# Group-norm deviations ahead of the last normalisation, and three splits of ScalarE moved, in a two-layer attention kernel

### Which function is being tuned?

```python
x = x + attention(group_norm(x, G=32, eps=1e-5))     # 12 heads of 64, S = 1024 tokens
# attention(v):
q, k, v = split(v @ Wqkv + b)                         # C = 768
scores  = scale * q @ k.T + rel_h[..., :, None] + rel_w[..., None, :]
out     = softmax(scores) @ v
return out @ Wproj + bproj
```

### Which lines change?

`deviations(n)` is called before `normalise_pair(lb, 5)`, and `variances_in(n)` before `attn_low(lb, 5)`. In the last pair the splits of attention tiles 0 to 3 are made at steps 10, 12, 14 and 14 in place of 8, 10, 12 and 14, on ScalarE and VectorE alike, and ScalarE splits weight chunk `QKV_CHUNKS + 1` after the fifth attention tile in place of before the last head's output is copied.

```diff
+ATTN_AT = {10: (0,), 12: (1,), 14: (2, 3)}
...
 # scalar: pair
-                    if last_pair and t in (8, 10, 12, 14):
-                        c = t // 2 - 4
+                    for c in ATTN_AT.get(t, ()) if last_pair else ():
 
                         act.wait_ge(sc_done, 2 * STEPS * g + STEPS + (0, 0, 6, 8)[c])
                         act.wait_ge(an_ready, PAIRS * lb + c + 2)
                         attn_high(c)
-                    if last_pair and t == 14:
-                        act.wait_ge(sc_done, 2 * STEPS * (g + 1))
-                        w_high(lb, QKV_CHUNKS + 1)
...
 # scalar: after the pairs
                 attn_high(4)
+                w_high(lb, QKV_CHUNKS + 1)
                 act.wait_ge(an_ready, PAIRS * (lb + 1) + 1)
                 attn_high(5)
...
 # vector: pair
-                    if last_pair and t in (8, 10, 12, 14):
-                        attn_low(lb, t // 2 - 4)
+                    for c in ATTN_AT.get(t, ()) if last_pair else ():
+                        attn_low(lb, c)
...
 # vector: after the pairs
                 means_out(n)
+                deviations(n)
                 normalise_pair(lb, PAIRS - 1)
+                variances_in(n)
                 attn_low(lb, 5)
-                deviations(n)
-                variances_in(n)
```

### What does the profiler show before the change?

How to read it: one execution, slowest core, us unless ns; L and a number is a source line. 1 busy time by engine, 2 the same in 40 slices (tenths; PEclk the granted TensorE clock), 3 DMA queues, 4 the chain that set the end, 5 groups by cost and what they waited for, 6 DMA issues and landing times.

```text
span 4067.3 us, 58749 instructions
## 1 busy us (share of the span) xinstructions
PE 3936.0 (97%) x18916; PEld 3026.3 (74%) x18916; DVE 2766.3 (68%) x2813; ACT 2081.9 (51%) x2248; POOL 367.0 (9%) x119
## 2 busy tenths in 40 slices
PE   7999999999999999999999999999999999999998
PEld 5966689666896668866688666886678866788666
DVE  5388843887438874488744886548864588645886
ACT  2267622776227763277522775337752377523674
POOL 2100021000210011100111001110011100111001
PEclk9999999999999999999999999999999999999999
DMA  7567556665566655766557675567655676566665
GB/s 267 220 204 209 178 213 236 204 202 169 213 251 198 192 169 213 259 200 200 167 217 255 195 210 177 211 240 212 187 190 220 232 201 188 194 227 230 190 194 188
DMA packets 294412, 846.34 MB, mean 208 GB/s; under 512 B 67112, under 2 KB 143272, under 8 KB 272112
## 3 DMA queue, kind: packets, MB, share of 16 engines
q1 hardware_dynamic: 275712, 841.12, 63.0%
q10 hardware_dynamic: 18432, 1.60, 0.3%
HBM read 626.29 MB, written 235.14 MB: 212 GB/s over the span
## 4 chain that ended last, share of the span: by engine, by line
PE 65%; issue 9%; DVE 8%; ACT 7%; DMA 6%; SPq 2%; ACTq 2%; POOL 0%; DVEq 0%; POOLq 0%
PE ps L523 12%; PE ps L525 12%; PE ps L524 12%; ACT R L769 5%; PE ps L552 5%; PE ps L571 5%; PE ps L573 4%; PE ps L592 4%; DMA R<-r_scratch 4%; PE ps L650 4%; PE ps L587 4%; PE ps L586 4%; DVE R L931 4%; ACTq L777 2%; DVE nmax L911 1%
## 5 line engine op out<-in xcount | busy, mean ns | idle before, releaser
L931 DVE TENSOR_TENSOR R<-p,R 128x1024 fp32r<-128x1024 f32 x768 | 951.9, 1240 | 245.5 <-ACT R L769 219.6
L766 ACT ACTIVATE p<-ps 128x1024 f32<-128x1024 f32 x768 | 790.2, 1029 | 554.8 <-PE ps L573 414.3
L911 DVE TENSOR_REDUCE nmax<-ps 128x1 f32<-128x1024 f32 x768 | 937.7, 1221 | 145.1 <-PE ps L552 139.6
L523 PE MATMUL ps<-R 128*128 128x512 f32 (+1 forms) x2880 | 1006.3, 349 | 18.8 <-DVE R L1007 8.6
L525 PE MATMUL ps<-R 128*128 128x512 f32 (+1 forms) x2880 | 1002.1, 348 | 0.0
L524 PE MATMUL ps<-R 128*128 128x512 f32 (+1 forms) x2880 | 1001.8, 348 | 0.0
L769 ACT ACTIVATE R<-ps 128x1024 fp32r<-128x1024 f32 x768 | 786.5, 1024 | 0.0
L1131 POOL TENSOR_TENSOR R<-wraw,R 128x1536 fp32r<-128x1536 f32 x97 | 360.0, 3711 | 3554.5 <-ACT R L757 3554.5
L523 PEld LDWEIGHTS ps<-R 128*128 128x128 f32 x2880 | 547.3, 190 | 96.5 <-DVE R L1007 10.9
L586 PE MATMUL ps<-R,V 128*65 128x512 f32 x1536 | 604.3, 393 | 10.8 <-ACT attn L757 8.6
L587 PE MATMUL ps<-R,V 128*64 128x512 f32 x1536 | 604.6, 394 | 0.0
(11 more groups left out here) (53 smaller groups left out, 2132.0 us busy)
## 6 DMA issues: line engine op xcount, KB each, us to landing
R<-q_scratch SPq DMA_DIRECT2D x96, 1024.0 KB, 6.8
R<-r_scratch SPq DMA_DIRECT2D x576, 128.0 KB, 5.3
wraw<-in_wqkv SPq DMA_DIRECT2D x75, 768.0 KB, 6.4
q_scratch<-R SPq DMA_DIRECT2D x48, 1024.0 KB, 4.7
k_scratch<-R SPq DMA_DIRECT2D x48, 1024.0 KB, 4.0
r_scratch<-R SPq DMA_DIRECT2D x48, 1024.0 KB, 5.1
R<-k_scratch SPq DMA_DIRECT2D x192, 256.0 KB, 4.2
R<-k_scratch SPq DMA_DIRECT2D x96, 512.0 KB, 5.7
```

Source lines behind the costliest of these rows:

```text
L523: pe.matmul(out, a[0], b[0], start=first, stop=False)
L766: act.activation(p32[:, u % 2, :], D(u % 2), ACT.Exp, scale=SCALE).then_inc(probs_ready, 1)
L911: dve.tensor_reduce(nmax[:, e, j:j + 1], D(1) if spare and j % 2 else D(2), AX_X, ALU.max, negate=True).then_inc(max_taken, 1)
L931: dve.tensor_tensor(Pl[u % PROBS], p32[:, u % 2, :], Ph[u % PROBS], ALU.subtract).then_inc(lo_ready, 1)
```

### What were the times without the change?

| | |
|---|---|
| profiled execution | 4069.25 us, span 4067.3 us, mean granted clock 0.996 |
| TensorE busy | 3936.0 us (97%) |
| VectorE busy | 2766.3 us (68%) |
| ScalarE busy | 2081.9 us (51%) |
| GpSimd busy | 367.0 us (9%) |
| first boundary: end of pairs to end of m=2, k=4 | about 484 to 508 us |
| channel means reduced (L981) | starts 497.65 us, 0.16 us |
| weight chunk of 128x1536 split by ScalarE (L757) | starts 483.00 us, 1.57 us |
| resid load | issued 495.41 us, 11.4 us to landing (median of its kind) |

### Did it help?

Change in run time: -0.63%.

The changed kernel takes 4043.43 us (median of 4 runs, 4041.80 to 4049.47) against 4069.90 us (4 runs, 4065.34 to 4074.83): a ratio of 0.9937, 95% interval 0.9921 to 0.9953. That is 26.5 us less.

What follows compares the result with a forecast made beforehand. TensorE is busy 97% of the span, so only its waits or slow clock can give time. Wait and low clock both go, 8 x (2.15 + 1.7) = 31 us, with 4040 us expected, range 4033 to 4062.

Steps and rivals of the forecast that it cites:

- The main cause: At image boundaries TensorE waits for the deviations' reduce before tile m=2's third step; 17.2 us, 2.15 us per boundary, goes.
- The chain and its new times: First boundary: reduce ends near 499.6, TensorE wants it about 501; sixth tile ready near 503.4, asked for at about 505.
- The clock's term: Behind each boundary's wait, TensorE gets 0.74 then 0.58 of its clock for about 4.8 us; 1.7 us more, eight times.
- That the clock falls because TensorE stands still: At image boundaries the low clock follows TensorE's wait, against 1.00 before it, and goes with the wait.
- The moved splits: Attention splits end before TensorE reads them; the chunk's split moves some 3.9 us later, its GpSimd part covering the first statistics.
- The way to a slower result: GpSimd holds statistics and reciprocals: means about 2.7 us late, TensorE waits, clock falls, about 4079 us; 0.04 for slower.
- A residual load that lands late: At tile m=3, a residual load landing near 507 may give back a little of the gain.

### Why was the prediction right in its mechanism and too large in one term?

- **The main cause.** In each of eight image boundaries TensorE stood 1.7 to 2.5 us, 17.2 us in all, for a small reduce of VectorE. That reduce stood, in program order, behind a normalisation which waited for a round trip of the softmax sums through DRAM, though it needed nothing from it. With VectorE's order changed alone (the deviations in front of the normalisation, every split left in its place), that wait was gone and the kernel took 22.4 us less; the whole change took 26.5 us less in one timing and 24.2 us in another. With VectorE's order untouched and the sum asked for one step later in TensorE's loop, it took 20.5 us less.
- **The chain and its new times: right.** The prediction put the end of the reduce near 499.6 us, the start of the normalisation about 0.6 us later, the sixth tile near 503.4 us. The trace shows 499.3, 0.45 and 503.1 us, and TensorE waits for none of them.
- **The clock's term: its size was wrong.** The prediction added a wait of 2.15 us and a low clock of 1.7 us in each boundary, 8 x (2.15 + 1.7) = 31 us. The 1.7 us were right for one fall of the granted clock, but taken from the first boundary and multiplied by eight. The trace of before has the fall in four boundaries (0.72 of the clock over 6 us) and 1.00 in the other four. With that count the sum is 17.2 + 6.8 = 24.0 us; 24.2 and 26.5 us were measured. The interval of the ratio, 19 to 32 us less, holds 24, 26.5 and 31 us alike, so it is the trace and not the time that shows the size of this term, and that the time came out only 3 us above the forecast of 4040 us does not confirm it. The count is that of one execution: over 27 further executions of the kernel before, the mean granted clock ranged from 0.995 to 0.998. Of the fourteen timed last, the two at 0.995 took 4070.7 and 4072.4 us and the three at 0.998 took 4053.9 to 4056.9 us.
- **That the clock falls because TensorE stands still: right, and now shown.** With eight useless matmuls put into the wait the clock stayed full in all eight boundaries and the kernel took 5.6 us less (ratio 0.9986, 0.9976 to 0.9995), although the useful work resumed at nearly the same time. The wait makes a fall possible and not certain: four boundaries in eight had none. In a fall the matmuls of 128x512 start every 0.43 us, at full clock every 0.23 us, the clock's two levels of 1.2 and 2.4 GHz. The Trainium skill, "TensorE: Matmul & The Clock Gate", section "Part 1: The HAM clock gate (the "warmup" mystery)", says that the gate goes by how busy TensorE was recently and that the same kernel differs from run to run in it; these runs agree (a fall in four of eight like boundaries of one execution, and the spread of 0.995 to 0.998 over the executions above).
- **The moved splits: right that they are off the path.** With the splits moved alone and VectorE's order as before, the kernel measured a ratio of 1.0003 (0.9994 to 1.0013), although VectorE's fifth split takes 1.28 us in place of 2.73 once they are moved. GpSimd's part of the moved chunk starts 3.5 us later, where 3.9 us were forecast. Whether the splits add something on top of the new order stays open.
- **The way to a slower result did not come about.** It had GpSimd's weight split hold the statistics and the reciprocals as it had held the fifth split. With GpSimd's split running beside them, the first two statistics took 1.28 us (1.27 without it) and the reciprocals 0.25 us (0.23). Its price of about 4079 us does not follow from its own terms either: a wait of 2.7 us in place of 2.15 us in eight boundaries, with the same falls of the clock, is 4.4 us more than before, about 4075 us. The held split reads two tensors in SBUF, the statistics and the reciprocals read one. The Trainium skill, "SBUF — State Buffer", section "Who interferes with whom", states this division: a VectorE instruction with two SBUF inputs and a GpSimd instruction that reads SBUF exclude each other, one with at most one input outside the two-port modes is free. The trace agrees in both cases.
- **A residual load that lands late: hardly.** It cost TensorE 0.2 us in one boundary of eight in the first profile of the changed kernel, and 0.5 us in one in the second. The 11.4 us that it took to land in the first boundary before were the shortest of eight; their median is 12.5 us.

### What carries over to other kernels?

Look, on an engine that works in order, for a short operation that another engine waits for and that stands behind one waiting for a transfer; putting it in front, or asking for its result one step later (20.5 us less here), cost nothing here, since what follows had slack. Price a wait of TensorE with the clock behind it, but count the falls in every repetition instead of multiplying the first, and expect the count to differ between executions. An operation that was shortened off the path (2.73 to 1.28 us) brought nothing that could be measured by itself.

### What did the runs show of the hardware?

- Between 1.6 and 3.4 us the length of a wait alone did not decide whether the clock fell behind it. It fell after waits of 1.64 and 1.79 us and stayed up after 2.22, 3.10 and 3.16 us. In the kernel before, with waits of 1.7 to 2.5 us, it fell after 4 of 8; with the small sum asked for one step earlier, and waits of 3.0 to 3.4 us, after 6 of 8; with waits of 0.4 to 1.1 us, or with the waits filled with work (0.7 us or less left), none of 8.
- A fall mostly cost 1.7 us. Of those behind the four longest waits, 3.2 to 3.4 us, three cost 2.8 to 3.0 us (0.75 and 0.77 of the clock over 12 us), so a longer wait can cost twice: with 8.6 us more of waiting the kernel took 18.2 us longer, and 6.8 us of that were lost to the clock.
- Eight useless matmuls inside each wait made the kernel 5.6 us shorter.
